# The second part of the up product moves behind the turn of the next group's first tile

### What is the reference?

```
def reference(x, cond_8, W_base, b_base, As, Bs, w1, b1, w2, b2, centroids, w_route):
    # x: 8 x 512 x 512 f32 (4096 tokens); 8 experts, 512 -> 256 -> 512
    xc = einsum('btc,oc->bto', x, W_base) + b_base
    h  = einsum('btc,erc->bter', x, As)
    xc = xc + einsum('bter,eor,be->bto', h, Bs, cond_8) * 2.0
    logits = cosine(xc, centroids) + einsum('bsd,ed->bse', xc, w_route)
    gates  = softmax over the two largest logits, 0 elsewhere
    h   = gelu(einsum('bsd,edh->bseh', xc, w1) + b1)
    y   = einsum('bseh,ehd->bsed', h, w2) + b2
    return x + einsum('bse,bsed->bsd', gates, y)
```

### Which lines change?

`up` now makes one part `f` of the product, and TensorE's round calls the turns between and behind the parts: up part 0, turn of tile 0 of the next group, up part 1, turn of tile 1, and then both `down` as before. No instruction is added or left out, and no other engine's program changes.

```diff
-            def up(g, e):
+            def up(g, f, e):
 
                 wait(pe, g_lo_done, 2 * g + 2)
-                for f in range(FC):
-
-                    wait(pe, gelu_done, 2 * g - 1 + f if not isinstance(g, int) or g else 0)
-                    for k in range(KC):
-                        at = e * KC * F + k * F + f * P
-                        last = split_product(...)
-                    last.then_inc(up_done, 1)
+                wait(pe, gelu_done, 2 * g - 1 + f if not isinstance(g, int) or g else 0)
+                for k in range(KC):
+                    at = e * KC * F + k * F + f * P
+                    last = split_product(...)
+                last.then_inc(up_done, 1)
...
             def stage(g, e, place):
-                up(g, e)
-                for a in range(2):
-                    turn_rows(g + 1, a)
+                for f in range(FC):
+                    up(g, f, e)
+                    turn_rows(g + 1, f)
                 if not is_first(g):
                     for a in range(2):
                         down(g - 1, a, expert_before(e, place))
```

More of the change, by code:

```diff
@@ L1150, in turn_rows @@
                 last.then_inc(rows_turned, 1)
-            def up(g, e):
+            def up(g, f, e):
                 wait(pe, g_lo_done, 2 * g + 2)
-                for f in range(FC):
-                    wait(pe, gelu_done, 2 * g - 1 + f if not isinstance(g, int) or g else 0)
-                    for k in range(KC):
-                        at = e * KC * F + k * F + f * P
-                        last = split_product(ps_hid[:, f, 0:SLOTS], (w_hi[:, at:at + P], w_lo[:, at:at + P]),
-                                             (g_hi[:, k, :], g_lo[:, k, :]), k == 0, k == KC - 1)
-                    last.then_inc(up_done, 1)
+                wait(pe, gelu_done, 2 * g - 1 + f if not isinstance(g, int) or g else 0)
+                for k in range(KC):
+                    at = e * KC * F + k * F + f * P
+                    last = split_product(ps_hid[:, f, 0:SLOTS], (w_hi[:, at:at + P], w_lo[:, at:at + P]),
+                                         (g_hi[:, k, :], g_lo[:, k, :]), k == 0, k == KC - 1)
+                last.then_inc(up_done, 1)
             def down(g, a, e):
```

### What does the profiler show before the change?

How to read it: one execution, slowest core, us unless ns; L and a number is a source line. 1 busy time by engine, 2 the same in 40 slices (tenths; PEclk the granted TensorE clock), 3 DMA queues, 4 the chain that set the end, 5 groups by cost and what they waited for, 6 DMA issues and landing times.

```text
span 507.5 us, 10527 instructions
## 1 busy us (share of the span) xinstructions
PE 410.4 (81%) x2900; PEld 373.9 (74%) x2900; DVE 338.8 (67%) x756; ACT 260.8 (51%) x611; POOL 343.7 (68%) x289
## 2 busy tenths in 40 slices
PE   3998696979786776168989889998988899899960
PEld 3997595969786675168868778887878798788850
DVE  3378889899999999745555555565545466456640
ACT  2247645455556544135555556565645566555550
POOL 0169869688897975644766776767766767767672
PEclk9999979799898977559999999999998999999995
DMA  7366665556556662144887986897877888778784
GB/s 267 106 193 205 203 209 169 167 165 215 145 201 181 208 207 91 23 127 118 177 160 152 152 141 131 163 152 130 158 132 125 153 144 148 143 148 160 117 159 61
DMA packets 36690, 78.71 MB, mean 155 GB/s; under 512 B 9248, under 2 KB 9632, under 8 KB 36016
## 3 DMA queue, kind: packets, MB, share of 16 engines
q0 software_dynamic: 16512, 39.64, 42.6%
q1 hardware_dynamic: 20144, 38.67, 24.6%
HBM read 50.90 MB, written 35.78 MB: 171 GB/s over the span
## 4 chain that ended last, share of the span: by engine, by line
DMA 32%; PE 20%; DVE 19%; issue 16%; ACT 4%; POOL 4%; POOLq 1%; SPq 1%; DVEq 1%; ACTq 0%
DMA out<-y_out,scatter_ix 15%; DMA rows<-xc_rows,gather_ix 14%; PE ps_xc L1038 7%; DVE merged_lo L273 5%; PE ps_wb L1038 3%; PE ps_rows L1149 2%; ACT y_out L659 2%; DVE xc L721 2%; DVE row_hot L805 1%; DVE merged L712 1%; POOL out L482 1%; DMA x_in<-in_xT 1%; DMA bias_col<-in_base_bT 1%; POOL rows L474 1%; DVE logits L740 1%
## 5 line engine op out<-in xcount | busy, mean ns | idle before, releaser
L482 POOL DMA_INDIRECT out<-y_out,scatter_ix x70 | 112.1, 1602 | 53.5 <-issue 25.8
L474 POOL DMA_INDIRECT rows<-xc_rows,gather_ix x76 | 77.9, 1024 | 33.2 <-issue 19.0
L1030 PE MATMUL ps_hid<-g_hi,w_hi 128*128 128x256 f32 x288 | 81.8, 284 | 2.2 <-DVE g_lo L979 2.2
L1031 PE MATMUL ps_hid<-g_lo,w_hi 128*128 128x256 f32 x288 | 81.5, 283 | 0.0
L1032 PE MATMUL ps_hid<-g_hi,w_lo 128*128 128x256 f32 x288 | 81.5, 283 | 0.0
L1038 PE MATMUL ps_xc<-merged_hi,x_hi 128*128 128x264 f32 x256 | 60.3, 321 | 25.2 <-DVE merged_lo L273 24.8
L973 DVE COPY gate_table<-rows 128x8 f32 (+1 forms) x74 | 13.9, 188 | 84.2 <-DMA rows<-xc_rows,gather_ix 80.1
L1149 PE MATMUL ps_rows<-ident,rows 128*128 128x128 f32 x296 | 45.7, 291 | 26.3 <-DMA rows<-xc_rows,gather_ix 26.0
L1038 PEld LDWEIGHTS ps_xc<-merged_hi,x_hi 128*128 128x128 f32 x256 | 45.1, 215 | 29.0 <-DVE merged_lo L273 24.5
L979 DVE TENSOR_TENSOR g_lo<-ps_rows,g_hi 128x512 fp32r<-128x512 f32 x74 | 48.3, 688 | 20.4 <-ACT g_hi L645 20.1
L1030 PE MATMUL ps_y<-w_hi,h_hi 128*128 128x512 f32 x144 | 60.2, 418 | 0.0
(11 more groups left out here) (131 smaller groups left out, 908.5 us busy)
## 6 DMA issues: line engine op xcount, KB each, us to landing
x_in<-in_xT SPq DMA_DIRECT2D x32, 256.0 KB, 4.3
w_raw<-in_weights SPq DMA_DIRECT2D x16, 512.0 KB, 4.8
xc_rows<-xc SPq DMA_DIRECT2D x32, 256.0 KB, 2.3
out<-in_x SPq DMA_DIRECT2D x30, 256.0 KB, 4.5
b_sb<-in_b SPq DMA_DIRECT2D x8, 256.0 KB, 4.2
rows<-xc_rows,gather_ix POOLq DMA_INDIRECT x76
out<-y_out,scatter_ix POOLq DMA_INDIRECT x70, 5.0
base_nat<-in_base_w SPq DMA_DIRECT2D x1, 1024.0 KB, 5.1
```

The source lines that it names most:

```text
L474: pool.indirect_dma_start(rows[a][:], None, xc_rows, bass.IndirectOffsetOnAxis(ap=gather_ix[a][:, 0:1], axis=0))\
L482: pool.indirect_dma_start(out, bass.IndirectOffsetOnAxis(ap=ix[a][:, 0:1], axis=0), y[a][:], None, compute_op=ALU.add).then_inc(scattered[ ...
L1030: pe.matmul(dst, sta[0], mov[0], start=start, stop=False)
L1031: pe.matmul(dst, sta[0], mov[1], start=False, stop=False)
```

### What were the times without the change?

| | PE | DVE | ACT | POOL | clock of PE | DMA share |
|---|---|---|---|---|---|---|
| 0 to 218 us, busy us | 159.90 | 188.58 | 104.48 | 151.75 | 0.88 | 0.56 |
| 218 to 486 us, busy us | 244.38 | 144.78 | 151.21 | 182.39 | 0.98 | 0.78 |
| 486 to 508 us, busy us | 6.14 | 5.41 | 5.12 | 9.52 | 0.69 | 0.61 |

### Did it help?

Run time went up by 5.0%.

The changed kernel takes 538.03 us, the median of 4 runs (532.75 to 538.61), against 511.35 us (509.37 to 512.69). The ratio is 1.0502, with a 95% interval from 1.0427 to 1.0577: 26.7 us slower, outside the forecast range. The profiled execution took 537.55 us.

What follows compares the result with a forecast made beforehand. A ring of GpSimd's indirect DMAs and the waits between was taken to bound many rounds. Up to 1.4 us per two rounds gives 25 us over 36; 11 us was expected, so 522 us, range 510 to 533.

Steps and rivals of the forecast that it cites:

- the ring of waits: Group loop: gather, turns, first down product, y_raw, both scatters, gather of two rounds later; 15.6 us for two rounds.
- The place of the work: TensorE's turn: second up part, 1.4 us, moves behind the wait for rows, so the turn waits up to 1.4 us longer.
- Only the down product was followed: First turn to first down product: TensorE's moved part makes y_raw and both scatters up to 1.4 us later.
- The early turn: First tile's turn: little gain, as the landing sets when its buffer comes free; second gather may start some tenths later.
- Transfers issued further apart would land sooner: GpSimd's indirect DMAs: wider spacing speeds landing, one reason to expect 11 us, not 25; no size of its own.
- Less than half of the full 25 us: 36 rounds: 25 us if the ring bound every round; 11 us expected, as GpSimd's DMAs or scatter landings set some.

### Why was the prediction wrong?

The direction and the ring of waits were right; the size was not, because one branch of the wait for `y_raw` and the clock had been left out. The main cause of the 26.7 us is that TensorE's second up part, 12 matmuls and 1.4 us, moved from ahead of the wait for the gathered rows to behind it. It holds back `y_raw` (VectorE's bias addition) both by way of the down product and by way of GELU, `g_hi` and `g_lo`, with it the scatters, and behind these in GpSimd's order the gather of two rounds later. From the landing of the rows to `y_raw` it is 4.56 us instead of 2.83, and a round takes 8.17 us instead of 7.43.

- **The place of the work.** The prediction said that TensorE's work ahead of its wait for the gathered rows is free and behind it is not. Shown: six matmuls (0.7 us) added to each round of the kernel before cost 8.4 us behind the turns (519.2 us against 510.8) and 1.9 us ahead of them (512.7 us).
- **The ring over two rounds.** The prediction let the later `y_raw` delay both scatters and the gather of two rounds later. Right: with 0.8 us more between landing and `y_raw` (six matmuls added behind the turns) the kernel took 8 us more; with 1.14 us (the change, and `y_raw` put ahead of the second `g_lo`) 12 us; with 1.73 us (the change alone) 27 us; with 2.19 us (the change, and both turns put between the up parts) 36 us. The last two are the ones with most drops of the clock.
- **Only the down product was followed.** This step failed. The prediction put the delay of `y_raw` at up to 1.4 us, TensorE's part; it measured 1.73 us (4.56 against 2.83). But in VectorE's order `y_raw` stands behind both `g_lo`, these behind ScalarE's `g_hi`, and these behind the second GELU, which waits for the moved up part. In the changed kernel that branch ends after the down product. With `y_raw` put ahead of the second `g_lo`, the distance from landing to `y_raw` in the median round was 3.92 us instead of 4.34, 0.42 us less, and the kernel took 522.8 us instead of 538.0.
- **The early turn gave nothing that was seen.** The prediction expected little from turning the first tile early, as the landing sets when its buffer comes free. There is a second reason, read from the program: `g_hi` has one buffer, which the second up part still reads, so ScalarE can't evacuate the turned tile before that part ends. VectorE waited 87.1 us for `g_hi` in the whole run, before 20.1.
- **The clock was left out.** This term was missing. TensorE waited 37.9 us for rows at the turn instead of 18.7, and its granted clock fell to 1.2 GHz in 6 and 4 places within 30 rounds of two profiles, before in 1. With 0.7 us of matmuls that nothing needs put into that wait the profiled execution had no drop (clock 1.00 from 240 to 500 us), and the kernel took 529.9 us against 538.0: 6 to 8 us less, in spite of more work. By the Trainium skill, "TensorE: Matmul & The Clock Gate", section "HAM oscillation — how this bites in real kernels", a loop that waits for DMA between bursts of matmuls can fall back to the lower clock time and again. The trace agrees in part: it happened in 4 to 6 places of some 30 rounds, and not in every one.
- **Transfers issued further apart would land sooner.** The prediction took something off for this. Wrong in sign. The first gather took 4.83 us to its landing before and 5.14 and 5.12 us in the two profiles of the changed kernel, with the DMA share down from 0.81 to 0.74. The two scatters were issued closer together, 2.01 us apart instead of 2.24, with the gathers right behind them. That this bunching is what makes the gather slow was not tested.
- **Less than half of the full 25 us.** The prediction took 11 us for the moved part, on the ground that other waits set some of the rounds. TensorE's part alone cost about that: 522.8 us, 12 us over before, when `y_raw` no longer stood behind the second `g_lo`. The ground was right as well: of the 1.14 us by which `y_raw` then came later, 0.48 us was taken up by waits that shrank between `y_raw` and the second scatter, the one for the scatter before among them. That slack could be used only once; what came on top of it counted in full. That 11 and 12 us lie so close is in part luck: the prediction worked out no size for the slack, and its other ground, transfers that land sooner, was wrong in sign.
- **The sum.** About 12 us for TensorE's part, 7 us for `y_raw` behind `g_lo` (529.9 - 522.8) and 8 us for the clock (538.0 - 529.9). The split between the last two is rough: the clock's part was 6 to 8 us, and the kernel with `y_raw` first had one drop in its group loop behind 240 us, the one with the wait filled none in its profile.

The rival theory, that the later turn and gather of the second tile cost the time, does not hold for any large part of it: it asked for 512 to 518 us with both turns in front of the second up part, and that kernel took 547.0 us.

### What carries over to other kernels?

Where an engine waits for a transfer in each round, put work that nothing urgent needs ahead of the wait, and count what stands behind it at full price once the slack of the ring is used up (here about 0.5 us in two rounds). When an instruction moves, follow every in-order queue behind it, not only its own consumers: here a VectorE addition was late because of a GELU that it doesn't read. Turning a tile early was worth nothing here, as the buffer of the next step was still in use.

### What was not expected of the hardware?

Matmuls that nothing needs made the kernel faster: 529.9 us with six more per round in the wait, 538.0 us without. The drops of TensorE's clock differ from execution to execution of one program: in two profiles of the changed kernel there were 4 of them between 240 and 500 us (530.6 us) and 7 (537.6 us). In six of its runs the mean granted clock goes the same way: 0.913 and 0.914 in those of 530.6 and 532.8 us, 0.907 to 0.910 in the four of 537.4 to 538.6 us. So the drops are part of the spread of a kernel that idles like this.
